# Output projection of seven of eight tiles as split fp32r products, with new orders and bank table

## What was changed

For tiles 0 to 6 ScalarE writes the gated tile's high part (`y_high`), VectorE subtracts to get the low part (`y_low`), and TensorE does high x high, high x low and low x high, 12 fp32r products for a tile instead of 4 fp32 ones. The weights are split once (`w_out_high`, `w_out_low`). The parts lie in tensors that the input projection has finished with. Tile 7 stays as it was. The call lists of all four compute engines and the bank table are laid out anew, and one wait in `next_state` is looser. The diff, with most of the reordering left out:

```diff
+        y_hi, y_lo = xn_hi[:, 0, :, :], xn_lo[:, 0, :, :]
+        wo_hi, wo_lo = w_hi[:, :, HID:2 * HID], w_lo[:, :, HID:2 * HID]
+        woT_wide = woT[:, :, :].rearrange("p (k m) o -> p k (m o)", k=KT)
...
             def out_projection(n, half):
                 b, t = divmod(n, NT)
                 to = claim("out", n) if half == 0 else bank_of("out", n)
+                ms = range(half * NM // 2, (half + 1) * NM // 2)
+                if n == NN - 1:
...
                 if half == 0:
                     if n == 0:
-                        pe.wait_ge(wo_ready, NM)
-                    pe.wait_ge(*(y_ready, n + 1) if n < NN - 1 else (last_half, 1))
-                elif n == NN - 1:
-                    pe.wait_ge(y_ready, NN)
-                for m in range(half * NM // 2, (half + 1) * NM // 2):
-                    last = pe.matmul(to[:, 0:DIM], sz[:, b, m, t * P:(t + 1) * P], woT[:, m, :], start=(m == 0),
-                                     stop=(m == NM - 1), skip_group_check=True)
-                if n == NN - 1 and half == 1:
-                    last.then_inc(fill("out", n), 1)
+                        pe.wait_ge(wo_lo_ready, 1)
+                    pe.wait_ge(y_lo_ready, n + 1)
+                for m in ms:
+                    for y, w in ((y_hi, wo_hi), (y_hi, wo_lo), (y_lo, wo_hi)):
+                        wide = slice(m % 2 * DIM, (m % 2 + 1) * DIM)
+                        last = pe.matmul(to[:, 0:DIM], y[:, n % 2, m * P:(m + 1) * P], w[:, m // 2, wide],
+                                         start=(m == 0 and y is y_hi and w is wo_hi),
+                                         stop=(m == NM - 1 and y is y_lo), skip_group_check=True)
+                if half == 1:
+                    last.then_inc(y_used, 1)
...
+            def w_out_high():
+                act.wait_ge(wo_ready, NM)
+                wait_filled(act, "conv_3", 1)
+                act.activation(wo_hi, woT_wide, ACT.Copy).then_inc(wo_hi_ready, 1)
+
+            def y_high(n):
+                b, t = divmod(n, NT)
+                act.wait_ge(y_ready, n + 1)
+                if n == 0:
+                    wait_filled(act, "gu", 2 * NI - 1)
+                if n >= 2:
+                    act.wait_ge(y_used, n - 1)
+                act.activation(y_hi[:, n % 2, :].rearrange("p (m q) -> p m q", q=P), sz[:, b, :, t * P:(t + 1) * P], ACT.Copy).then_inc(y_hi_ready, 1)
...
                 n = states_before(c)
-                if n >= 3:
-                    dve.wait_ge(inter_done, n - 2)
+                if c >= 3:
+                    dve.wait_ge(inter_done, states_before(c - 2))
...
+            def w_out_low():
+                dve.wait_ge(wo_hi_ready, 1)
+                dve.tensor_tensor(wo_lo, woT_wide, wo_hi.bitcast(F32),
+                                  ALU.subtract).then_inc(wo_lo_ready, 1)
+
+            def y_low(n):
+                b, t = divmod(n, NT)
+                dve.wait_ge(y_hi_ready, n + 1)
+                if n >= 2:
+                    dve.wait_ge(y_used, n - 1)
+                dve.tensor_tensor(y_lo[:, n % 2, :].rearrange("p (m q) -> p m q", q=P), sz[:, b, :, t * P:(t + 1) * P],
+                                  y_hi[:, n % 2, :].bitcast(F32).rearrange("p (m q) -> p m q", q=P),
+                                  ALU.subtract).then_inc(y_lo_ready, 1)
...
             weights_low("x", 0)
+            exponent_bits(0)
+            magic_numbers(0)
             weights_low("x", 1)
             xn_low(0, 0)
             token_stats(1, 0)
             xn_low(0, 1)
-            exponent_bits(0)
+            token_stats(1, 1)
             mean_and_variance(1, 0)
-            magic_numbers(0)
-            exponent_bits(1)
-            magic_numbers(1)
-            clip_dt(0)
+            token_stats(1, 2)
             weights_low("z", 0)
-            tap(0, 1, 1)
+            token_stats(1, 3)
+            mean_and_variance(1, 1)
             weights_low("z", 1)
...
+            exponent_bits(1)
             tap(0, 1, 1)
             tap(0, 1, 2)
+            tap(0, 2, 1)
+            clip_dt(0)
             tap(0, 2, 2)
+            magic_numbers(1)
...
```

More of the change, by code:

```diff
@@ L37 @@
[L37 to L51, removed]
+    [("xn_0", 0), ("conv_0", 0), ("gu", 1), ("gu", 6), ("xtok", 1), ("z_0", 1), ("seg", 1), ("y", 0), ("cs", 1),
+     ("xtok", 2), ("seg", 10), ("seg", 13), ("seg", 16), ("seg", 17), ("y", 4), ("inter", 5), ("gu", 22),
+     ("down", 3)],
@@ L481, in _ @@
             fuse_low(1)
+            take_magic(2, 2)
             fuse_low(2)
-            cs_low(0)
+            d_times_x(1)
             decayed_x(0)
[L485 to L488, removed]
+            for i in range(3, 6):
+                fuse_low(i)
+            decayed_x(1)
+            for i in range(6, 11):
+                fuse_low(i)
             decayed_state(1)
-            for i in range(4, 7):
+            decayed_state(2)
+            for i in range(11, 15):
                 fuse_low(i)
[L492 to L496, removed]
+            gated(0)
+            decayed_state(3)
+            d_times_x(2)
+            decayed_state(4)
             decayed_x(2)
-            decayed_state(3)
-            gated(0)
-            decayed_state(4)
             cs_low(1)
@@ L814, in _ @@
             turn_xn(1, 0, 2)
+            gates(3, 0)
             turn_xn(1, 0, 3)
-            gates(3, 0)
             turn_xn(1, 1, 0)
-            turn_xn(1, 1, 1)
             tokens_of_b(0)
-            turn_xn(1, 1, 2)
+            for i in range(1, 4):
+                turn_xn(1, 1, i)
             tokens_of_b(1)
+            turn_dt(0)
+            tokens_of_b(2)
             gate_up(0)
[L823 to L826, removed]
+            dt_projection(1)
             convolved(0, 1)
@@ L829, in _ @@
             cumulative_da(0)
-            gate_up(3)
-            dt_projection(1)
-            gate_up(4)
+            sums_of_da(0)
             turn_tokens(0)
+            gate_up(1)
+            convolved(2, 1)
+            for i in range(2, 5):
+                gate_up(i)
+            convolved(3, 1)
+            convolved(4, 1)
             gate_up(5)
-            sums_of_da(0)
+            down(0)
             gate_up(6)
-            convolved(2, 1)
+            segments(0, 0)
+            down(1)
@@ L838, in _ @@
             gate_up(7)
-            convolved(3, 1)
-            chunk_states(0)
[L841 to L849, removed]
-            segments(0, 1)
[L851 to L855, removed]
+            down(2)
+            gate_up(8)
+            down(3)
@@ L856, in _ @@
+            gate_up(9)
+            down(4)
+            turn_tokens(1)
+            down(5)
+            convolved(5, 1)
+            gates(0, 1)
+            down(6)
+            gate_up(10)
+            down(7)
+            gate_up(11)
+            down(8)
+            chunk_states(0)
+            down(9)
+            segments(0, 1)
+            from_states(0)
             segments(0, 2)
-            down(7)
+            gate_up(12)
             segments(0, 3)
-            down(8)
-            segments(1, 0)
@@ L904, in _ @@
-            gates(2, 1)
-            turn_tokens(3)
-            segments(3, 2)
-            down(13)
+            segments(2, 3)
+            tokens_of_b(3)
+            segments(3, 0)
+            tokens_of_b(4)
+            turn_inter(1)
+            segments(3, 1)
+            gate_up(16)
+            gates(3, 1)
+            chunk_states(2)
+            turn_tokens(3)
+            tokens_of_b(5)
+            from_states(2)
             turn_tokens(4)
-            down(14)
             out_projection(0, 0)
@@ L927, in _ @@
             sum_of_squares(0)
-            down(15)
-            segments(4, 1)
-            down(16)
+            from_states(3)
+            within_chunks(3, 0)
+            within_chunks(3, 1)
+            out_projection(1, 0)
+            out_projection(1, 1)
             within_chunks(3, 2)
             within_chunks(3, 3)
-            down(17)
+            chunk_states(4)
+            segments(4, 1)
             turn_inter(3)
+            segments(4, 2)
+            from_states(4)
+            segments(4, 3)
@@ L935, in _ @@
+            gate_up(17)
+            down(12)
+            sum_of_squares(1)
             gate_up(18)
-            segments(4, 2)
+            within_chunks(4, 0)
+            within_chunks(4, 1)
+            down(13)
             gate_up(19)
-            segments(4, 3)
+            down(14)
             gate_up(20)
-            tokens_of_b(5)
+            down(15)
             gate_up(21)
-            tokens_of_b(6)
-            out_projection(1, 0)
-            out_projection(1, 1)
-            segments(5, 0)
@@ L946, in _ @@
-            sum_of_squares(1)
-            segments(5, 1)
+            down(16)
             out_projection(2, 0)
             out_projection(2, 1)
-            segments(5, 2)
+            segments(5, 0)
             sum_of_squares(2)
+            turn_tokens(5)
```

(151 more changed lines are left out.)

572 lines of the change are left out of this document (259 added, 313 removed).

## What the kernel has to compute

```python
xn = layernorm(x)
# mamba branch (HID = 512, H = 32 heads, N = 128, CHUNK = 32)
zxbcdt = xn @ W_in.T
z, xBC, dt = split(zxbcdt)
xBC = silu(causal_conv(xBC, 4 taps) + bias)
xs, B, C = split(xBC)
dt = clip(softplus(dt + dt_bias), 0.001, 0.1)
y = chunked_scan(xs, dt, -exp(A_log), B, C, D)
y = y * silu(z)
y = y * rsqrt(mean(y * y) + 1e-6) * norm_w
mamba = y @ W_out.T
# ffn branch (I = 768), weights rounded to e4m3
fuse = silu((xn @ gate_q) * gate_scale) * ((xn @ up_q) * up_scale)
out = x + mamba + (fuse @ down_q) * down_scale
```

## The kernel as it stood

| | before |
|---|---|
| median of 2 runs, us | 168.28 (167.43 to 169.13) |
| profiled execution, its own time, us | 167.91 |
| its span in the trace, us | 166.1 |
| PE busy, us (share) | 149.3 (90%) |
| PEld busy | 114.6 (69%) |
| DVE busy | 125.0 (75%) |
| ACT busy | 112.4 (68%) |
| POOL busy | 105.5 (64%) |
| chain that ended last | PE 61%, DVE 12%, ACT 9%, POOL 7%, issue 6%, DMA 3% |
| output projection, L766, PE busy | 17.0 us |
| mean granted TensorE clock, 20 to 30 us | 0.83 of full speed |
| mean granted TensorE clock, 30 to 160 us | 1.00 |

### One profiled run, no edit

One profiled execution on the slowest core, in us unless ns is written; L12 is line 12 of the kernel. 1 busy time (PEld: TensorE's weight loads), 2 busy tenths in 40 slices (PEclk: granted clock), 3 DMA queues, 4 the chain that ended last, 5 costly groups with the idle time before them and its releaser, 6 DMA issues.

```text
span 166.1 us, 4009 instructions
## 1 busy us (share of the span) xinstructions
PE 149.3 (90%) x1505; PEld 114.6 (69%) x1505; DVE 125.0 (75%) x239; ACT 112.4 (68%) x210; POOL 105.5 (64%) x119
## 2 busy tenths in 40 slices
PE   0589659989999969899999999999999999999793
PEld 0367447668798667789566797549988836866681
DVE  0869997987989997999796855747868794795531
ACT  3346973884889978999759899996772492482200
POOL 1204999960798954712259595637988698589750
PEclk9999987999999999999999999999999999999987
DMA  5999522000000000000000100000000130000101
GB/s 164 367 396 379 143 104 101 3 6 0 0 6 15 18 15 4 2 12 4 0 4 9 31 12 4 0 4 16 2 10 0 24 118 4 0 4 32 37 2 63
DMA packets 7539, 8.77 MB, mean 53 GB/s; under 512 B 2928, under 2 KB 6192, under 8 KB 7520
## 3 DMA queue, kind: packets, MB, share of 16 engines
q1 hardware_dynamic: 6960, 8.03, 14.6%
q10 hardware_dynamic: 560, 0.49, 0.9%
HBM read 7.27 MB, written 1.25 MB: 51 GB/s over the span
## 4 chain that ended last, share of the span: by engine, by line
PE 61%; DVE 12%; ACT 9%; POOL 7%; issue 6%; DMA 3%; ACTq 0%; DVEq 0%; POOLq 0%
PE bank L658 13%; PE bank L609 11%; PE bank L672 5%; PE bank L719 4%; PE bank L766 4%; PE bank L707 4%; PE bank L731 4%; PE bank L588 4%; PE bank L743 4%; DMA const<-in_consts 3%; PE bank L585 2%; DVE xbc L1410 2%; PE bank L697 2%; PE bank L752 2%; DVE w_lo L1362 2%
## 5 line engine op out<-in xcount | busy, mean ns | idle before, releaser
L405 POOL TENSOR_TENSOR fuse_lo<-fuse,fuse_hi 128x256 fp32r<-128x256 f32 x24 | 17.4, 733 | 16.0 <-ACT fuse_hi L1111 15.7
L1523 DVE TENSOR_TENSOR mix<-bank,btcb 128x512 f32<-128x512 f32 x32 | 21.8, 686 | 6.7 <-ACT bank L1133 6.3
L1410 DVE SCALAR_TENSOR_TENSOR xbc<-bank,par,xbc 128x511 f32<-128x511 f32 (+2 forms) x36 | 25.7, 741 | 1.1 <-ACT xbc L1060 0.8
L1133 ACT ACTIVATE bank<-bank 128x512 f32<-128x512 f32 x32 | 18.1, 582 | 7.1 <-PE bank L707 7.0
L609 PE MATMUL bank<-xn_hi,w_hi 128*128 128x512 f32 x44 | 15.3, 430 | 3.8 <-DVE w_lo L1362 3.2
L766 PE MATMUL bank<-woT,sz 128*128 128x256 f32 x64 | 17.0, 413 | 0.3 <-POOL sz L433 0.3
L423 POOL TENSOR_TENSOR xn<-state,decay_all 128x512 f32<-128x512 f32 x12 | 12.7, 1058 | 5.9 <-DVE state L1473 3.5
L658 PE MATMUL bank<-xn_hi,gate_q 128*128 128x256 f32 x48 | 14.4, 322 | 2.0 <-DVE xbc L1410 1.3
L1127 ACT ACTIVATE xdiag<-xdt 64x256 f32<-64x256 f32 x32 | 13.2, 414 | 3.8 <-DVE xdt L1454 2.1
L609 PE MATMUL bank<-xn_lo,w_hi 128*128 128x512 f32 x44 | 14.4, 410 | 0.0
L766 PEld LDWEIGHTS bank<-woT,sz 128*128 128x128 f32 x64 | 12.3, 201 | 3.0 <-DVE mix L1523 1.2
(11 more groups left out here) (134 smaller groups left out, 413.2 us busy)
## 6 DMA issues: line engine op xcount, KB each, us to landing
out<-x_sb SPq DMA_DIRECT2D x8, 128.0 KB, 1.8
x_sb<-in_x SPq DMA_DIRECT2D x3, 256.0 KB, 7.8
xbc<-in_gate_w SPq DMA_DIRECT2D x1, 768.0 KB, 7.6
xbc<-in_up_w SPq DMA_DIRECT2D x1, 768.0 KB, 9.5
sz<-in_down_w SPq DMA_DIRECT2D x1, 768.0 KB, 12.5
at_s<-in_seg_s SPq DMA_DIRECT2D x2, 304.0 KB
at_l<-in_seg_l SPq DMA_DIRECT2D x2, 304.0 KB
mix<-in_w_x SPq DMA_DIRECT2D x1, 512.0 KB, 6.0
```

Source lines behind the costliest of these rows:

```text
L405: pool.tensor_tensor(fuse_lo[:, k % 3, :], fuse[:, k % 3, :], fuse_hi[:, k % 3, :].bitcast(F32), ALU.subtract).then_inc(lo_ready, 1)
L1133: act.activation(src[:, :], src[:, :], ACT.Exp).then_inc(seg_exp, 1)
L1410: dve.scalar_tensor_tensor(out=xbc[:, b, i, k:S], in0=src[:, 0:S - k], scalar=convw[:, i, TAPS - 1 - k:TAPS - k], in1=xbc[:, b, i, k:S], o ...
L1523: dve.tensor_tensor(mix[:, n % 2, GM * q:GM * (q + 1), :], bank_of("seg", 4 * n + q)[:, :].rearrange("p (g t) -> p g t", g=GM), cb.unsquee ...
```

## A guess before measuring

TensorE was taken to bound about 70 to 120 us, then a chain passing between it and the elementwise engines. 168.3 - 1.0 (projection) - 2.5 (new order) = 164.8, rounded up to 165.0 us for new waits; range 161.5 to 169.0.

## Measured

New time over old: 0.9597, so faster.

The kernel after takes 159.37 us (median of 11 runs, 159.15 to 160.86), the kernel before 167.7 us (median of 10 runs beside it, 165.32 to 169.13). The ratio is 0.9597, with a 95% interval of 0.9548 to 0.9646: about 4% faster, 8.3 us by the medians. Ratios here leave out the executions that lie over 1.5% above the fastest of the same kernel, while medians are over all; where a kernel's times are spread, the two differ.

The account below looks back on a forecast made before the run.

Parts of the forecast that it names:

- the rest of the reordering: All reordering other than moving the low parts of the z weights earlier: nothing put down for it.
- the early stage: TensorE's 3.2 us wait for the z weights' low part and 1.85 us of lower clock afterwards; 2.5 us gain expected.
- the split projection: Output projection in fp32r products for seven tiles: 2.0 us freed, 1 us charged for new elementwise work, net gain 1.0 us.
- the slower clock: After the z weights wait, 18 products take 6.02 us where the later rate would give 4.17; 1.85 us lost.
- The products: TensorE's projection: twelve fp32r products take 1.51 us against 1.79 in fp32, freeing 0.28 us a tile, about 2.0 over seven.
- The roundings and subtractions: Per tile, ScalarE rounding about 0.63 us and VectorE subtraction about 0.68; most should hide, 1 us charged.
- The way to slower: y's queued roundings hold TensorE 1.3 us at each of the last three or four tiles; about 172 us, slower given 0.15.

## Afterwards

### Why the prediction was wrong in size

The direction was right, but I forecast 165.0 us with a range of 161.5 to 169.0, and it took 159.37 us against 167.7 (ratio 0.9597, 0.9548 to 0.9646). The measured gain is 8.3 us by the medians, where I had 3.3.

**The main cause.** The new orders and bank table carry most of it, together with the one looser wait, which was not tried alone. With the projection put back in plain fp32 and the new splits gone, but the new orders, banks and the looser wait kept, the kernel took 161.17 us (ratio to before 0.9634, 0.9567 to 0.9701). The split products add 1.8 us: the kernel after with fp32 products and all its lists and splits kept took 161.18 us, 159.37 us with the fp32r products.

**"Nothing is put down for the rest of the reordering."** This is the step that failed. I took the one wait that stood out, 3.2 us in front of the z products, and set everything else to zero without a reason. With the lists only up to the first gate piece and four early banks of the new layout, the kernel took 165.63 us; with all lists and banks, and fp32 products, 161.18 us. So what I had put at nothing brought 4.45 us, the largest part. By the medians the forecast was 2.5 for the early stage, 0 for the rest and 1.0 for the split projection; measured were 2.05, 4.45 and 1.8, which is 8.3 us.

| kernel | median us | fastest us | profile: clock | span | PE idle | PE busy |
|---|---|---|---|---|---|---|
| before | 167.7 | 165.1 | 0.979 | 166.1 | 16.8 | 149.3 |
| before, with the early orders and banks | 165.63 | 165.33 | 1.000 | 163.7 | 16.7 | 147.05 |
| after, with fp32 products | 161.18 | 161.12 | 1.000 | 159.4 | 14.05 | 145.35 |
| after | 159.37 | 159.15 | 0.999 | 156.9 | 13.5 | 143.4 |

The last four columns are of the profiled execution, and PE idle is the span less PE busy. The first row's profile ran at a lower clock than the others, so its distance to the second is in part the clock. The step from 163.7 to 159.4 us of span has the same products on TensorE and the same granted clock of 1.00; it is made of all the other order and bank changes, with the looser wait. 2.6 us of its 4.3 us are less idle time and 1.7 us less busy time. The windows of the two (PE busy, PEld, DVE, ACT, POOL, clock, DMA share, GB/s), first the kernel with the early orders and banks:

```profile
0.00:40.00 40.00, 29.84 (x156) 22.98 (x157) 34.18 (x68) 25.06 (x43) 22.02 (x22) 1.00 0.47 173
40.00:100.00 60.00, 57.97 (x610) 46.02 (x609) 48.75 (x91) 52.42 (x97) 37.94 (x41) 1.00 0.05 9
100.00:150.00 50.00, 49.51 (x628) 36.71 (x627) 35.27 (x68) 33.80 (x69) 37.13 (x46) 1.00 0.05 15
150.00:164.00 14.00, 9.73 (x116) 7.58 (x114) 5.66 (x14) 1.26 (x2) 8.06 (x12) 1.00 0.12 40
```

and the kernel after with fp32 products:

```profile
0.00:40.00 40.00, 30.57 (x160) 22.63 (x161) 34.06 (x68) 25.51 (x44) 21.99 (x22) 1.00 0.48 173
40.00:100.00 60.00, 58.24 (x619) 46.66 (x618) 51.52 (x95) 56.65 (x107) 39.10 (x41) 1.00 0.05 9
100.00:150.00 50.00, 50.00 (x689) 36.90 (x688) 39.55 (x75) 31.08 (x65) 42.57 (x52) 1.00 0.07 20
150.00:160.00 10.00, 6.54 (x42) 5.43 (x40) 4.27 (x12) 1.05 (x2) 3.60 (x6) 0.98 0.09 29
```

0.7 us of the idle time lie before 40 us, 0.3 from 40 to 100, 0.5 from 100 to 150, and 1.1 from 150 us to the end of the span (3.97 against 2.86 us). No single wait is the answer; it is a sum of waits of 1.4 us or less, such as one of 1.3 us for a conv tile's last tap that became 0.4 us. The shorter busy time lies in three groups of products: the transposes of the normalised input are busy for 2.9 us instead of 3.8, the products of the FFN's high activations with the gate weights for 13.6 instead of 14.3, and those of the high part with the down weights for 13.3 instead of 14.1. Every other group differs by 0.3 us at most, up or down. Why the three are shorter is not shown. The Trainium skill (Perfetto Trace Analysis, Identifying the Most-Contended Engine) says that matmul busy time is a poor measure of closeness to the roofline, because matmuls are pipelined; this case agrees, since the same products are busy for 147.05 us in one order and 145.35 us in another.

**The early stage: "of these 5 us I expect 2.5 to survive".** The 5 us were the wait of 3.2 us and 1.85 us of lower clock behind it. With the early part of all lists and its banks the median fell by 2.05 us, near the forecast, but that is luck, for it did not come the way I had said. At a granted clock of 1.00 the kernel was no faster than before (165.33 to 165.69 us against 165.06 to 165.91 us): nothing of the wait itself can be seen to survive, and what the median gained goes with the clock. The reason was wrong too, that VectorE's list alone holds the wait. With VectorE's list alone edited, so that both z low parts stand first, the kernel took 169.38 us (ratio 1.0067) with the wait still 3.1 us long: ScalarE's high part and a conv tap between the two halves came just as late. With the early part of all four lists but the old bank table it took 169.26 us (ratio 1.0179): the z products no longer waited for the weights, but for a bank (1.8 us), and the first B tile for another (2.9 us). With lists and banks together no such wait was left, but later waits of 1.4, 1.3 and 1.0 us stood in the same trace. The Trainium skill (Perfetto Trace Analysis, Optimization Strategy) says that consistent gaps on the engine that should be saturated can mean that there is not enough SBUF or PSUM for the next tile; here the gaps were single ones, but the two waits of 1.8 and 2.9 us are that case.

**The clock.** I counted 1.85 us for the slower clock as a fixed cost of the kernel before: 18 products took 6.02 us behind the wait of 3.2 us, where three times 1.39 us is 4.17 us. Each early stretch at 1.2 GHz in the profiles here stood behind a TensorE wait of 2.9 to 3.2 us, and the profiles at full clock whose longest wait after the start was 1.4 us or less had none there. But the cost is not in every execution. The 51 executions of the kernel before that ran beside the experiments, by their mean granted clock:

| granted clock | executions | us |
|---|---|---|
| 1.000 | 13 | 165.06 to 165.91 |
| 0.977 to 0.980 | 26 | 167.07 to 168.31, and one of 169.54 |
| 0.969 | 12 | 168.88 to 169.54 |

The profile of the kernel before, from which the forecast was made, is of the middle kind (0.979), with lower stretches at 22 to 28 us and at 160 to 164 us. The middle of the 13 at full clock is 165.4 us, 2.3 us below the median of 167.7 us. The kernel after took 159.15 and 159.17 us at 1.000, so about 6.2 of the 8.3 us are there at full clock, and some 2 us go with executions at a lower clock. Whether the executions of the kernel before at 1.000 had the wait of 3.2 us too is not known, since none of them was profiled. The Trainium skill (TensorE: Matmul & The Clock Gate, What's actually happening) says that the slower clock is the default and that activity releases it. The trace agrees behind the wait, where the granted clock was 0.50 from 24 to 26 us, 0.69 in the next 2 us and 1.00 after that while TensorE worked; it does not at the start, where the profile's rows give 1.00 from 6 us on although TensorE had been idle for 6.0 us.

**The products.** Forecast: 0.28 us a tile, 2.0 us in all. Measured: 1.8 us by the medians, and 2.1 us in the chain of waits, where the seven tiles took 10.77 us in fp32r and 12.87 us in fp32 with the same orders, 0.30 us a tile. The term was right. The Trainium skill (FP8 and Floating Point Precision, TensorE Precision Notes) gives true fp32 as four passes; here 1.73 us for four fp32 products against 1.43 us for twelve fp32r ones is a factor of 3.6 for one product, somewhat less than four.

**The roundings and subtractions, charged at 1 us.** They cost nothing that the runs can tell (161.18 against 161.17 us), although VectorE's took 0.90 us each on average and not 0.68, so this charge was too high. The some 9 us of new work were the seven tiles alone (7 times 1.31 us); with the weights it is 12.9 us by the trace. The new orders place each pair while TensorE has other work, and ScalarE got back 3.8 us, as it loads 14 activation tables instead of 17 (1.28 us each).

**The way to slower.** I priced it at 172 us, with TensorE held by y's two roundings. In the old orders it was real, and dearer: the products alone, put into the old lists at places of my choice, took 181.08 us (ratio 1.083), with 4.7 us of TensorE's waits for the low part of y, and 4.5 us for the input of a state product, which VectorE's list held back while it waited 4.54 us for a rounding. The new lists remove it. None of the rows behind the prediction shows that; the lists in the diff do.

**What stays open.** The order and bank changes between the first gate piece and the end, and the looser wait, were not tried one by one, so the 4.45 us that they bring are shown as a whole only. A small part may belong to the early stage, since my early bank table was not that of the kernel after and brought a wait of 1.4 us of its own; TensorE's idle time before 40 us differs by 0.7 us between the two. The edit of TensorE's end, the last two down projections ahead of the sum of squares of tile 6, put into the kernel with the early orders and banks, gave 0.2 us (165.39 against 165.63 us), not told apart from nothing.

### What to carry to other kernels

When a change rewrites the order of every engine, the order is the change: compare the lists and the bank table call by call, and do not put zero for what has not been read. A wait belongs to all the lists that pass through it and to the buffer that the waiting call needs; moving one call in one list moved the releaser and not the end of the wait, and orders without their banks made the kernel slower. Work added to engines with slack was free once its two steps had been given room between producer and consumer; put into the old lists at places of my choice, it made the kernel 13 us slower. And a profile is one execution: see which of the kernel's usual times and clocks it has before a stretch of it is counted as a fixed cost.

### What was unexpected of the hardware

- The kernel before ended in groups of times that go with the granted clock: 19 executions lay at 165.2 to 165.4 (clock 1.000), 167.1 to 168.2 (0.979) and 168.9 to 169.5 us (0.969, one of them 0.980). With the early orders and banks seven of ten lay at 165.3 to 165.9 us, and of the kernel after eight of eleven at 159.15 to 159.51 us.
- At the end of the kernel before, TensorE ran at a clock of 0.59 from 160 to 162 us, 2.1 us behind a wait of only 1.05 us; with the early orders in the old bank table the same wait at the end (1.1 us) was followed by a clock of 1.00.
- VectorE's subtraction of 128 x 512 took 0.67 to 0.69 us each time for the activations in the early stage, which reads one operand from a PSUM bank. For y, which reads both from SBUF, four of seven took 0.67 to 0.73 us and three took 1.05, 1.15 and 1.26 us. GpSimd worked on tiles of 128 x 256 or 128 x 512 during nearly all of the three long ones, and for 0.08 us of the shortest; but in two short ones (0.69 and 0.71 us) it was busy all the time too, in part with operations of 128 x 1, so what makes the difference is not shown.
